# Graph attention stack: the query term folded into the shift row, and the shift row held as two bf16 rows

**Trace summary.** How to read it: one execution, slowest core, us unless ns; L and a number is a source line. 1 busy time by engine, 2 the same in 40 slices (tenths; PEclk the granted TensorE clock), 3 DMA queues, 4 the chain that set the end, 5 groups by cost and what they waited for, 6 DMA issues and landing times.

```text
span 393.3 us, 6127 instructions; the slowest of 8 cores (385.5 to 393.3 us)
## 1 busy us (share of the span) xinstructions
PE 314.6 (80%) x2162; PEld 159.0 (40%) x2162; DVE 298.0 (76%) x669; ACT 232.0 (59%) x367; POOL 58.3 (15%) x89
## 2 busy tenths in 40 slices
PE   1296898997975689999897766996968889989960
PEld 0132222331321357777675533795433323333320
DVE  0199899989687689999998846334797978786666
ACT  1053688795751478888583215571558768786640
POOL 8320022315426000000104200001100000001103
PEclk9999899998995999999999856898999989999995
DMA  6995000000005800000000000000023030100001
GB/s 133 200 179 91 1 2 1 2 0 1 2 0 83 132 0 2 2 2 2 2 1 3 1 0 0 2 2 0 5 50 121 0 109 2 54 1 2 0 0 53
DMA packets 11065, 12.23 MB, mean 31 GB/s; under 512 B 4438, under 2 KB 6870, under 8 KB 11036
## 3 DMA queue, kind: packets, MB, share of 16 engines
q0 software_dynamic: 3456, 6.29, 10.3%
q1 hardware_dynamic: 7580, 5.56, 5.2%
HBM read 17.47 MB, written 0.66 MB: 46 GB/s over the span
## 4 chain that ended last, share of the span: by engine, by line
PE 52%; DVE 28%; issue 9%; ACT 5%; DMA 4%; POOL 1%; SPq 0%; POOLq 0%; DVEq 0%; ACTq 0%
PE ps L908 7%; PE ps L898 5%; PE ps L1050 5%; PE ps L918 4%; DVE vf L1244 4%; DMA arena<-in_brow 4%; DVE arena L1320 4%; PE ps L794 4%; PE ps L1019 3%; PE ps L994 3%; DVE ks L1186 3%; PE ps L816 3%; PE ps L825 2%; PE ps L1061 2%; PE ps L836 2%
## 5 line engine op out<-in xcount | busy, mean ns | idle before, releaser
L673 ACT ACTIVATE arena<-mask_n,cols 128x512 f32<-128x512 f32 x38 | 27.2, 721 | 28.3 <-DVE mask_n L1499 28.2
L1404 DVE CUSTOM_DVE_ANT_0 arena<-ps,mask_n 128x1024 f32<-128x1024 f32 x32 | 39.0, 1218 | 3.4 <-PE ps L898 3.2
L794 PE MATMUL ps<-xT,wts 128*32 128x512 f32 x224 | 35.4, 675 | 6.3 <-DVE ks L1186 2.6
L642 ACT ACTIVATE arena<-arena,shmx 128x1024 f32<-128x1024 f32 x32 | 36.8, 1148 | 5.9 <-DVE shmx L1404 5.1
L1320 DVE SCALAR_TENSOR_TENSOR arena<-ps,mask_t 128x1024 f32<-128x1024 f32 x32 | 38.1, 1214 | 0.1
L580 ACT ACTIVATE arena<-arena 128x1024 f32<-128x1024 f32 x32 | 32.2, 1046 | 8.1 <-DVE arena L1320 8.1
L1050 PE MATMUL ps<-arena,v 128*33 128x512 f32 x128 | 34.0, 616 | 0.0
L908 PE MATMUL ps<-ident,arena 128*128 128x128 f32 x256 | 33.7, 274 | 0.3 <-ACT arena L619 0.3
L908 PEld LDWEIGHTS ps<-ident,arena 128*128 128x128 f32 x256 | 29.3, 140 | 5.9 <-issue 2.1
L816 PE MATMUL ps<-qs,ks 128*128 128x512 f32 x64 | 24.4, 466 | 7.8 <-DVE arena L1320 6.0
L994 PE MATMUL ps<-mask_t,ident_b 128*128 128x512 bf16 x72 | 28.6, 397 | 1.9 <-ACT ps L660 1.9
(11 more groups left out here) (152 smaller groups left out, 606.8 us busy)
## 6 DMA issues: line engine op xcount, KB each, us to landing
mask_t<-in_adj_t POOLq DMA_DIRECT2D x16, 256.0 KB, 11.6
adj_n<-in_adj_n POOLq DMA_DIRECT2D x8, 256.0 KB, 19.7
qs<-row_d SPq DMA_DIRECT2D x3, 512.0 KB, 4.8
ks<-row_d SPq DMA_DIRECT2D x3, 512.0 KB, 4.0
x<-in_x SPq DMA_DIRECT2D x2, 256.0 KB, 8.2
out<-x SPq DMA_DIRECT2D x2, 256.0 KB, 2.2
wts<-in_wts SPq DMA_DIRECT2D x1, 448.0 KB, 20.0
arena<-in_brow SPq DMA_DIRECT2D x1, 256.0 KB, 14.8
```

The costliest lines, as they stand in the source:

```text
L642: act.activation(prob1[:, n % RING1, :], prob1[:, n % RING1, :], ACT.Exp, scale=-1.0, bias=shmx[:, n % 4:n % 4 + 1], accum_out=den[:, n:n ...
L673: act.activation(prob[:, r, :], src, ACT.Exp, bias=bias).then_inc(s_exp[layer], 1)
L794: mm = pe.matmul(ps[D * r:D * r + D, head_bank(stage, e), :], wts[:, weights(stage, name), D * h:D * h + D], xT[:, cut(c)], start=True, st ...
L1404: dve.tensor_tensor_reduce(prob1[:, n % RING1, :], pf[:, 2 * (n % 2) * HALF:(2 * (n % 2) + 2) * HALF], mask_n[:, i, :], 1.0, -LEAST, ALU.a ...
```

**Starting point.**

| what | us |
|---|---|
| median of 3 runs (395.15 to 396.34) | 395.56 |
| the profiled execution, device time | 395.05 |
| span of its slowest core (6) | 393.3 |
| spans of the eight cores | 385.5 to 393.3 |
| TensorE, VectorE, ScalarE busy in the span | 314.6, 298.0, 232.0 |
| granted TensorE clock, mean of core 6 | 0.925 |

**Task.**

```python
# third layer, one head; the fourth does the same for 4 heads of 32 features
e = leaky_relu(s_i[:, :, None] + s_j[:, None, :], negative_slope=0.2)
mask = (adj > 0) | jnp.eye(N, dtype=bool)
e = jnp.where(mask[None], e, -jnp.inf)
attention = softmax(e, axis=-1)
h = elu(einsum('bij,bjo->bio', attention, Wh))

# fourth layer
e = ei[:, :, :, None] + ej[:, :, None, :]
e = jnp.where(e > 0, e, 0.2 * e)
e = jnp.where(adj[None, None] > 0, e, -9e15)   # a row without neighbours gives the mean of all values
att = softmax(e, axis=-1)
h = elu(einsum('bhij,bhjd->bhid', att, Wh))
```

**Modification.** The row now holds the shift less 0.2 times the query term, which is max(0.2 best, best + 0.8 query), where `best` is the maximum of the key terms. It is rounded to a bf16 high part, and the rest is a bf16 low part. The two rows (0 and 32) replace the three; the matmul that adds them has 33 rows of bf16 in place of 128 rows of 32-bit. The matmuls, activations and vector operations that made the query rows are gone, as are their DMAs in the fourth layer; each block of 128 queries is placed by two DMAs in place of one. Queries without neighbours are found from the maxima of head 0, in place of the sixteen count matmuls; their output is the sum of the values (made with one set of four matmuls) times the mark, on GpSimd. In the fourth layer the turn-back of a half's sums stands one pair of tiles later.

```diff
-        sel = sb("sel", [P, P], F32R)
+        sel = sb("sel", [PLACED, P], BF16)
-        rowst = sb("rowst", [P, NODES], F32R)
+        rowst = sb("rowst", [PLACED, 2, NODES], BF16)
+        parts = sb("parts", [P, 2, BLOCKS, PLACED], BF16)
...
                 for it in blocks(c):
-                    sp.dma_start(rows_of[3][n][ROW_SHIFT:ROW_SHIFT + 1, it * P:(it + 1) * P].bitcast(F32),
-                                 nshift[:, n % 2, it:it + 1]).then_inc(s_place[n][c], 16)
+                    for at in (0, LOW):
+                        sp.dma_start(rowst[at:at + 1, n % 2, it * P:(it + 1) * P], parts[:, n % 2, it, at:at + 1]
+                                     ).then_inc(s_place[n][c], 16)
...
+            pool.wait_ge(s_vtot, 1)
+            for c in range(2):
+                pool.wait_ge(s_alone, c + 1)
+                for it in blocks(c):
+                    pool.tensor_scalar(spare[:, it, :], vtot[:, :], alone[:, it:it + 1], None, ALU.mult).then_inc(s_spare, 1)
...
-            def rows_high(stage, c):
-                act.wait_ge(s_ev["row_ps"], ev("row_ps", stage, c))
-                act.wait_ge(s_sel, 5)
-                for at in (ROW_HIGH, ROW_LOW):
-                    ins = act.activation(rowst[at:at + 1, cut(c)], ps[at:at + 1, bank_of(stage, c, "row"), :], ACT.Copy, scale=SLOPE)
-                ins.then_inc(s_ev["row"], 1)
...
-            def query_rows(stage, c):
-                for at in (ROW_HIGH, ROW_LOW):
-                    mm = pe.matmul(ps[at:at + 1, bank_of(stage, c, "row"), :], aa[:, stage - 2, 0:1], xT[:, cut(c)],
-                                   start=True, stop=True, skip_group_check=True)
-                mm.then_inc(s_ev["row_ps"], 1)
...
-                    mm = pe.matmul(ps[ROW_SHIFT:ROW_SHIFT + 1, bank_of(layer, c, "place"), k * P:(k + 1) * P],
-                                   nshift[:, 0, it:it + 1], ident[:, :], start=True, stop=True, skip_group_check=True)
+                    mm = pe.matmul(ps[0:PLACED, bank_of(layer, c, "place"), k * P:(k + 1) * P],
+                                   parts[:, 0, it, :], ident_b[:, :], start=True, stop=True, skip_group_check=True)
...
-                    pe.matmul(ps[:, r, :], sel[:, :], rows_of[layer][n][:, cut(c)], start=False, stop=True, skip_group_check=True
+                    pe.matmul(ps[:, r, :], sel[:, :], rowst[:, n % 2, cut(c)], start=False, stop=True, skip_group_check=True
...
                     if s == QUERIES_AT:
-                        pe.wait_ge(s_ev["row2"], ev("row2", layer, 1))
                         spread_term(layer, 1, 0, "si")
...
-                        if e >= BLOCKS and e % BLOCKS == 1:
+                        if e >= BLOCKS and e % BLOCKS == 3:
                             turn_back((e - BLOCKS) // TILES, (e - BLOCKS) % TILES // BLOCKS)
...
-            pe.wait_ge(s_half[2], 2)
-            for c in range(2):
-                for j in range(BLOCKS):
-                    mm = pe.matmul(ps[:, 4 + c, :], ones_b[:, :], mask_t[:, j, cut(c)], start=j == 0, stop=j == BLOCKS - 1)
-            mm.then_inc(s_cnt, 1)
-
             pe.wait_ge(s_ev["si"], ev("si", 3, 0))
             turn_x(3, 1)
-
-            pe.wait_ge(s_empty, 1)
             spread_term(3, 1, 1, "keys")
...
-            def row_low(stage, c):
-                row = rowst[ROW_LOW:ROW_LOW + 1, cut(c)]
-                dve.wait_ge(s_ev["row"], ev("row", stage, c))
-                dve.scalar_tensor_tensor(row, ps[ROW_LOW:ROW_LOW + 1, bank_of(stage, c, "row"), :], SLOPE, row.bitcast(F32),
-                                         ALU.mult, ALU.subtract).then_inc(s_ev["row2"], 1)
...
-                for k in range(2):
-                    dve.tensor_copy(to[:, :, k, :], got[:, :, k, :])
+                dve.tensor_scalar(to[:, :, 0, :], got[:, :, 0, :], 1.0 - SLOPE, None, ALU.mult)
+                dve.tensor_copy(to[:, :, 1, :], got[:, :, 1, :])
...
                 link(dve.scalar_tensor_tensor(shift[:, at], best, LEAST, query, ALU.max, ALU.add))
-                dve.scalar_tensor_tensor(nshift[:, n % 2, at], shift[:, at], SLOPE, shift[:, at], ALU.mult, ALU.max
-                                         ).then_inc(s_shift[layer], 1)
+                high, low = parts[:, n % 2, at, 0], parts[:, n % 2, at, LOW]
+                dve.scalar_tensor_tensor(high, best, SLOPE, shift[:, at], ALU.mult, ALU.max)
+                link(dve.scalar_tensor_tensor(most[:, at], best, SLOPE, shift[:, at], ALU.mult, ALU.max))
+                dve.tensor_tensor(low, most[:, at], high, ALU.subtract).then_inc(s_shift[layer], 1)
                 dve.wait_ge(s_shift[layer], 2 * n + c + 1)
+                if layer == 3 and n == 0:
+                    dve.tensor_scalar(alone[:, at], best, -0.5 * BIG, None, ALU.is_le).then_inc(s_alone, 1)
...
-            dve.wait_ge(s_cnt, 1)
-            dve.tensor_scalar(empty[:, :], pf[:, 4 * HALF:6 * HALF], -BIG * NODES, None, ALU.is_equal).then_inc(s_empty, 1)
-            row_low(3, 0)
```

More of the change, by code:

```diff
@@ L66 @@
 EARLY = 2
-ROWS_AT, VALUES_AT, QUERIES_AT, PLACE_AT = 0, 1, 2, 6
+VALUES_AT, QUERIES_AT, PLACE_AT = 1, 2, 6
 FALLBACK_AT = 9
-ROW_SHIFT, ROW_HIGH, ROW_LOW = 0, 32, 64
+LOW = 32
+PLACED = LOW + 1
 W3 = D + 1
@@ L95, in build @@
         pf = ps[:, :, :].rearrange("p b n -> p (b n)")
-        row_d = nc.dram_tensor("row_d", (4, 2 * H, NODES), F32, kind="Internal").ap()
+        row_d = nc.dram_tensor("row_d", (2, 2 * H, NODES), F32, kind="Internal").ap()
         ident = sb("ident", [P, P])
@@ L142, in build @@
         ks = sb("ks", [P, H, NODES], F32R)
-        rowst = sb("rowst", [P, NODES], F32R)
+        rowst = sb("rowst", [PLACED, 2, NODES], BF16)
+        parts = sb("parts", [P, 2, BLOCKS, PLACED], BF16)
+        alone = sb("alone", [P, BLOCKS])
+        vtot = sb("vtot", [P, F])
         wide_q, wide_k = qs[:, :, :].bitcast(F32), ks[:, :, :].bitcast(F32)
-        rows_of = {2: [rowst[:, :]], 3: [(rowst[:, :], qs[:, 3, :])[n % 2] for n in range(H)]}
         first_si8 = mask_n[:, 4:8, :].rearrange("p a n -> p (a n)").bitcast(F32).rearrange("p (k n) -> p k n", n=NODES)
@@ L177, in build @@
         spare = cut_of(9216, BLOCKS, F)
-        empty = cut_of(10240, NODES)
-        rowp = arena[0:8, 12416:16512].bitcast(F32R).rearrange("p (k n) -> p k n", n=NODES)
+        rowp = arena[0:8, 12416:14464].rearrange("p (k n) -> p k n", n=NODES)
         brow = cut_of(0, 4, F)
@@ L190, in build @@
         shift = sb("shift", [P, BLOCKS])
-        nshift = sb("nshift", [P, 2, BLOCKS])
+        most = sb("most", [P, BLOCKS])
         rden = sb("rden", [P, IB])
@@ L201, in build @@
         s_sel = sem("s_sel")
-        s_zero = sem("s_zero")
         s_wa = sem("s_wa")
@@ L211, in build @@
         s_diag = sem("s_diag")
-        s_cnt = sem("s_cnt")
-        s_empty = sem("s_empty")
         s_chain = sem("s_chain")
@@ L219, in build @@
         s_head_lo = sem("s_head_lo")
-        s_stored = [sem(f"s_stored{kind}") for kind in range(4)]
+        s_stored = [sem(f"s_stored{kind}") for kind in range(2)]
         s_out = sem("s_out")
@@ L251, in build @@
         s_back = sem("s_back")
-        s_spare_ps = sem("s_spare_ps")
+        s_vtot_ps = sem("s_vtot_ps")
+        s_vtot = sem("s_vtot")
+        s_alone = sem("s_alone")
         s_spare = sem("s_spare")
@@ L260, in build @@
         s_si8 = [sem(f"s_si8{n}") for n in range(H)]
-        s_rows = [sem(f"s_rows{n}") for n in range(H)]
         s_place = [[sem(f"s_place{n}{c}") for c in range(2)] for n in range(H)]
@@ L269, in build @@
             "xT_ps": (0, 1, 2, 3), "xT": (0, 1, 2, 3),
-            "row_ps": (2, 3), "row": (2, 3), "row2": (2, 3), "col_ps": (2, 3), "col": (2, 3),
-            "keys_ps": (2, 3), "si_ps": (2, 3), "si": (2, 3), "hrow_ps": (3,), "hrow": (3,), "hrow2": (3,),
+            "col_ps": (2, 3), "col": (2, 3),
+            "keys_ps": (2, 3), "si_ps": (2, 3), "si": (2, 3), "hrow_ps": (3,), "hrow": (3,),
             "v_ps": (0, 1, 2, 3), "v": (0, 1, 2, 3), "vsum": (3,),
@@ L283, in bank_of @@
             if stage == 2:
-                return {"y": (7, 6), "xT": (7, 6), "keys": (4, 5), "si": (1, 6), "row": (2, 6), "col": (3, 3), "v": (7, 7),
+                return {"y": (7, 6), "xT": (7, 6), "keys": (4, 5), "si": (1, 6), "col": (3, 3), "v": (7, 7),
                         "place": (0, 4)}[what][c]
             if stage == 3:
-                return {"xT": (6, 0), "keys": (7, 4), "si": (0, 6), "row": (1, 6), "col": (2, 2), "v": (3, 5), "hrow": (6, 5),
+                return {"xT": (6, 0), "keys": (7, 4), "si": (0, 6), "col": (2, 2), "v": (3, 5), "hrow": (6, 5),
                         "place": (3, 4)}[what][c]
@@ L367, in _ @@
                 sp.wait_ge(s_ev["hrow"], ev("hrow", 3, c))
-                for kind in range(3):
-                    sp.dma_start(row_d[kind, :, cut(c)], rowp[:, kind, cut(c)].bitcast(F32)).then_inc(s_stored[kind], 16)
+                for kind in range(2):
```

(75 more changed lines are left out.)

8 lines of the change are left out of this document (removed).

**Outcome.** Slower: a run takes 11.9% more time than it did.

The kernel takes 444.13 us (438.61 to 446.04), the kernel before took 395.95 us in the same comparison: a ratio of 1.119 (95% interval 1.108 to 1.130), 12% slower where 2.4% faster was forecast. In some executions of any of the kernels one die or core ran at a lower clock and some per cent longer; the ratios leave these out, the medians do not. The core shown is core 2, the slowest.

The account below looks back on a forecast made before the run. No engine was taken as full throughout; the binding one alternates. Gains of 3.5 us (third layer's start), 2.5 us (between layers), 1.5 and 2 us (fourth layer) sum to 9.5 us, less a little for the slowest core: 386.5 us, range 382 to 391.5.

Parts of the forecast that it names:

- The step that failed: Fourth layer's placing: eight pieces a half instead of four, 0.6 us issue each, 2.0 us landing, fitting head 0's seven tiles.
- The case of dearer 2-byte pieces: Fourth layer: 2-byte pieces cost twice as much, each head starts some 4 us late, kernel 398 us; slower given 0.04.
- The scores' narrower weights: Scores' matmuls: narrower weights gain nothing, as their step in the chain of waits is 0.23 us, as the bf16 mask's.
- The third layer's start: 236 to 250 us: removing query rows (1.87 us) and TensorE's low-row wait (2.86 us) gains 3.5 of 4.7 us.
- Between the layers: Before the fourth layer: without counts, test and low row VectorE's maxima start earlier; with the shorter shift placing, 2.5 us gained.
- The fourth layer: Start: fewer ScalarE activations and copies, no TensorE query rows, 1.5 us; steady part: later turn-back, 2 us.
- the later turn-back: Fourth layer's steady part: one pair later hides TensorE's 5.8 us wait for VectorE's copy; 2 us gained after give-back.
- The sum: Whole kernel: gains of 9.5 us, less a little for the slowest core, giving 386.5 us.

**Why the prediction was wrong.**

**The main cause.** The bf16 shift rows of the fourth layer are placed by small DMAs that scatter 128 pieces each; the pieces are 2 bytes long, and such pieces land far later than 4-byte ones. With the same DMAs at 4 bytes a piece and nothing else changed, they landed in 2.0 us instead of 9.6 us (median) and the kernel took 398.35 us instead of 444.13 us; and with 2-byte pieces (and so twice as many DMAs) put into the kernel before, and nothing else changed, it became 21 us slower (417.96 beside 396.52 us). The doubled number isn't the cause: the run with 4-byte pieces has it too. In the slowest core of the changed kernel TensorE stood still for 16.8 us before the second head and 4.1 us before a later one, 20.9 us in all, and ran much of the fourth layer at half clock (a granted clock of 0.67 from 306 to 382 us, 0.98 in the kernel before). An estimate of how slowly the pieces land: the 2,048 pieces of the second head were issued from 306.2 us and all had landed by 333.1 us; sixteen engines in 26.9 us make 210 ns for each piece and engine on average. DMAs of 128 4-byte pieces were issued every 0.6 us without piling up, which is at most 75 ns. The recorded packets don't show the difference (9 ns, median, at either size), so where on the way the time goes stays open. Of the Trainium skill, the page "DMA: Bandwidth & Descriptors", in its Specifications, says that a transfer below 512 B is done as a read-modify-write. Both sizes here are below that, and in the traces their median landing differs by more than a factor of four (9.6 and 2.0 us), so here the measurement decides: what matters is whether a piece is 2 or 4 bytes. Whether a read-modify-write is the mechanism no run here shows.

**The step that failed.** The new placing DMAs were priced by their number: eight instead of four in a half, at 0.6 us of issue each and 2.0 us to land, so 6.8 us, which "just fits" the seven tiles before the head. The issue was right (0.60 us each). The landing time was taken from the 4-byte pieces of the kernel before, and that is the term that failed: 9.6 us instead of 2.0 us in the median, and 16.8 us of standing still where none was forecast. The case of dearer 2-byte pieces was named as the way to lose, at twice the price and 398 us, and given 0.04. It happened, at nearly five times the landing time and 444.13 us. That guess also left out what a stopped TensorE does next, which is to come back at 1.2 GHz.

**The scores' narrower weights "give nothing".** Right for the narrower type, wrong for the fewer rows. The step of 0.23 us that the prediction took from the chain was a step between matmuls of 128 rows. With 128 rows a tile of the third layer takes 1.34 us, in 32-bit before and in bf16 after. With 33 rows the weight loads on either side no longer run beside a matmul, and it takes 1.64 us. The kernel with 4-byte pieces went from 398.35 to 387.53 us when its selecting matmul was widened to 128 rows, with zeros in the added ones; these two times are from two comparisons, in which the ratios to the kernel before were 1.002 and 0.978. Of the Trainium skill, the page "TensorE: Matmul & The Clock Gate", in the section "Why this matters for your kernels", says that a single matmul with K=32 takes the same time as one with K=128. The trace agrees for the matmul by itself (0.40 and 0.39 us) and shows that it doesn't hold for a stream in which such matmuls alternate with full ones.

**The third layer's start, 3.5 us forecast from the query rows and the low row that are gone.** The mechanism was right and the stretch gave more: from the first score to the first weighing it fell from 12.6 to 8.1 us. The 33 rows took part of it back in the rest of the layer (24.4 to 26.0 us), so the layer gained 2.9 us. With 4-byte pieces and 128 rows it gained 5.6 us (37.0 to 31.4 us); the full clock that came back 2.3 to 2.8 us after the first score, and in most cores 4.9 to 5.4 us in the kernel before, has a part in that.

**Between the layers, 2.5 us forecast from the counts of neighbours that are gone.** Wrong: without the sixteen count matmuls the stretch took 19.8 us after 19.3 us. The counts and the test had stood in VectorE's way as forecast, but the counts had also kept TensorE at work while it waited for the second half's norm. Without them it idled 2.97 us, and in most cores its clock was then at half for about 17 us. In the kernel with 4-byte pieces the stretch took 20.4 us; with the sixteen matmuls put back and nobody waiting for them it took 17.4 us at full clock and the kernel 392.5 us. So 1.9 of the 2.5 us were there (19.3 to 17.4 us), and the clock took them.

**The fourth layer, 3.5 us forecast (1.5 at its start, 2 from the later turn-back).** The size was right once the 2-byte pieces and the 33 rows were taken away: its stretch fell from 86.1 to 82.7 us with 4-byte pieces and 128 rows. TensorE's matmuls of the turn-back waited 0.8 us for VectorE's copy there, and 5.8 us in the kernel before. How the 3.4 us share out between the two was not measured.

**The sum.** With 4-byte pieces and 128 rows, but still the half clock between the layers, the kernel took 387.53 us, 2.2% below the kernel before and close to the 386.5 us forecast. In the medians over the cores that is 7.9 us of the 9.5 us forecast: 5.6 us in the third layer, 1.1 us lost between the layers, 3.4 us in the fourth. That the sum comes near is in part luck, as a term too small made up for one that was lost. What was missed was the price of what replaced it.

**Open.** Why the clock came back soon after the first wait in the kernel before with 2-byte pieces (4.5 to 5.7 us in the eight cores) and only after 10 to 53 us in the changed kernel. With 128 rows in place of 33 it came back after 7 to 11 us and the changed kernel took 427.08 us, so the rows have a part in it. That kernel still loses 39.6 us to the 2-byte pieces (427.08 - 387.53) where the kernel before lost 21 us; most of it is standing still, 35.2 us in its slowest core against 21.4 us. Why a 2-byte piece lands so late is open as well, and no run scattered 2-byte pieces in a DMA that carries 512 B in all, as those of 4-byte pieces do (256 B with 2-byte ones).

**What to carry to other kernels.**

Halving the type of data that small DMAs scatter can make them slower: look at the bytes of each contiguous piece, and try pieces of 4 bytes even if half is padding. A matmul with fewer rows than its neighbours isn't cheaper and can cost the overlap of the weight loads on both sides; pad it with zero rows and compare. Before removing TensorE work that fills a wait, ask what the clock will do without it, and price every wait on TensorE with the half clock that follows.

**What the runs showed of the hardware.**

- DMAs of 128 pieces landed in 2.0 us (median) at 4 bytes a piece and in 9.6 us at 2 bytes, at the same number of DMAs and packets. The recorded packets take 9 ns (median) at either size; what shows is the late landing, and that 512 KB broadcasts issued behind the 2-byte pieces on the same queue took 15.3 us, 6.2 us behind 4-byte pieces.
- Between 128-row neighbours at full clock a matmul of 33 rows and 512 columns made a tile of the third layer 0.30 us longer than one of 128 rows, and none of it shows in its own duration (0.40 and 0.39 us), only in the starts of the weight loads. At 128 rows, 32-bit and bf16 rows gave the same 1.34 us.
- Sixteen matmuls whose result nobody reads made a kernel about 1.2% faster (ratios to the kernel before of 1.002 and 0.990); TensorE's granted clock over the 17 us around them was 1.00 instead of 0.69.
